# A recurrent and adapter-mix layer on eight cores: weight pieces sorted by kind of core, later row tiles transposed by transfers, the two programs swapped in place

## The edit

The weights are laid out in memory in twelve equal pieces of 2048 columns, eight with k and v and four with r of two blocks, in an order of their own for each kind of core. For even cores the order is the one of before. For odd cores the eight k and v pieces come first; the four r pieces are issued in slots 13, 21, 29 and 37. All tiles from the third chunk on are transposed by transfers; those of the third chunk are taken in slots 8, 9, 10, 12 and later ones two slots earlier than before. The fifth to ninth row tile of odd cores waits for pieces 2 to 6. Rows 2 and 3 are issued once row 0 has landed. FIRST is placed in the `If`, SECOND in the `Else`.

```diff
-FIRST = Half(0, 5, 3, 6, [2, 3, 4, 5, 5], list(range(12, 38, 2)) + [44, 52, 60], [32, 36],
+KV = [("kv", eb) for eb in range(NB)]
+R = [("r", i) for i in range(NB // 2)]
+FIRST = Half(0, 5, 3, 6, KV[0:3] + R[0:1] + KV[3:4] + R[1:2] + KV[4:6] + R[2:3] + KV[6:8] + R[3:4],
+             [2, 4, 6, 7, 7], list(range(12, 38, 2)) + [44, 52, 60], [], [32, 36],
...
-SECOND = Half(5, 3, 3, 2, [2, 3, 4, 5, 5],
+SECOND = Half(5, 3, 3, 2, KV + R, [2, 3, 4, 5, 6],
               [13, 17, 21, 25, 29, 33, 37, 40, 43, 46, 49, 51, 54, 57, 60, 62],
-              [54, 58],
+              [13, 21, 29, 37], [54, 58],
...
 def tr_slot(t):
     c, tb = divmod(t, TPC)
-    return 4 + tb if c == 1 else NB * (c - 1) + 2 * tb
+    if c == 1:
+        return 4 + tb
+    if c == 2:
+        return (8, 9, 10, 12)[tb]
+    return NB * (c - 1) - 2 + 2 * tb
 def by_transfer(t):
     c, tb = divmod(t, TPC)
-    return c >= 2 and tb < 3
+    return c >= 2
...
-    def load_kv(e, eb):
-        e.dma_start(out=w_kvr[:, eb * W_EB: eb * W_EB + 2 * D],
-                    in_=d_w[eb, :, 0:2 * D]).then_inc(q_w[eb], 16)
-
-    def load_r(e, i):
-        e.dma_start(
-            out=w_kvr[:].rearrange("p (b c) -> p b c", c=W_EB)
-            [:, 2 * i:2 * i + 2, 2 * D:W_EB],
-            in_=d_w[2 * i:2 * i + 2, :, 2 * D:W_EB].rearrange("b p c -> p b c")
-        ).then_inc(q_wr[i], 16)
+    def load_w(e, i):
+        e.dma_start(out=w_kvr[:, i * W_POS:(i + 1) * W_POS], in_=d_w[i]).then_inc(q_w[i], 16)
...
+        if not half.w_at:
+            for i in range(N_W_SHARED, N_W):
+                load_w(e, i)
         e.wait_ge(t_warm, 1)
...
+            if n in half.w_at:
+                load_w(e, half.w_at[n])
...
     def either(e, program):
-        with e.If(e.partition_id() % 2 == 1):
+        with e.If(e.partition_id() % 2 == 0):
+            program(e, FIRST)
+        with e.Else():
             program(e, SECOND)
-        with e.Else():
-            program(e, FIRST)
...
         def _(e):
-            for t in range(TPC):
-                load_rows(e, t, t)
+            load_rows(e, 0, 0)
+            load_rows(e, 1, 1)
+            e.wait_ge(q_x[0], 16)
+            load_rows(e, 2, 2)
+            load_rows(e, 3, 3)
             either(e, sync_program)
```

More of the change, by code:

```diff
@@ L35, with __init__ @@
 N_CST = 122
-W_EB = 3 * D
+N_W = NB + NB // 2
+W_POS = 2 * D
+N_W_SHARED = 8
 class Half:
-    def __init__(self, n_warm, n_main, lead, ring_from, x_after, mix_slots, wo_slots, ahead, rest):
+    def __init__(self, n_warm, n_main, lead, ring_from, weights, x_after, mix_slots, w_slots,
+                 wo_slots, ahead, rest):
         self.n_warm = n_warm
@@ L51, in __init__ @@
         self.ring_from = ring_from
+        self.weights = weights
         self.x_after = x_after
+        self.w_at = {slot: N_W_SHARED + i for i, slot in enumerate(w_slots)}
         self.mix_at = {slot: u for u, slot in enumerate(mix_slots)}
@@ L57, in __init__, with kv_pos, r_pos @@
         self.n_rest = len(rest)
+    def kv_pos(self, eb):
+        return self.weights.index(("kv", eb))
+    def r_pos(self, i):
+        return self.weights.index(("r", i))
     def cols(self, m):
@@ L66, in xnt_slot @@
     def xnt_slot(self, c):
-        return c - self.n_warm if c >= self.n_warm else self.n_main + c % 2
+        if c >= self.n_warm:
+            return c - self.n_warm
+        return c if c == 2 else self.n_main + (c + c // 3) % 2
     def tiles(self):
@@ L109, in tile_at @@
 def tile_at(slot, last):
[L111 to L114, removed]
+    for t in range(TPC, last):
+        if tr_slot(t) == slot:
             return t
@@ L141, in build_program @@
     d_xt = nc.dram_tensor("xt", [D, TOK], F32, kind="ExternalInput").ap()
-    d_w = nc.dram_tensor("w", [NB, P, W_EB], F32, kind="ExternalInput").ap()
+    d_w = nc.dram_tensor("w", [N_W, P, W_POS], F32, kind="ExternalInput").ap()
     d_wo = nc.dram_tensor("wo", [2, P, 4 * D], F32, kind="ExternalInput").ap()
@@ L150, in build_program @@
     sb = lambda name, shape, dt: es.enter_context(nc.sbuf_tensor(name, shape, dt))
-    w_kvr = sb("w_kvr", [P, NB * W_EB], BF16)
+    w_kvr = sb("w_kvr", [P, N_W * W_POS], BF16)
     w_o = sb("w_o", [P, NB * D], BF16)
@@ L195, in build_program @@
     q_x = [sem(f"q_x{i}") for i in range(N_ROWS)]
-    q_w = [sem(f"q_w{i}") for i in range(NB)]
-    q_wr = [sem(f"q_wr{i}") for i in range(NB // 2)]
+    q_w = [sem(f"q_w{i}") for i in range(N_W)]
     q_wo = [sem(f"q_wo{i}") for i in range(2)]
@@ L315, in tensor_program @@
         e.wait_ge(q_w[1], 16)
-        product(pk[1], w_kvr, W_EB, rows, 0, HC)
+        product(pk[1], w_kvr, W_POS, rows, 0, HC)
         transposes(3, head_bank[3], last_head_bank)
-        product(pv[1], w_kvr, W_EB + D, rows, 0, HC)
+        product(pv[1], w_kvr, W_POS + D, rows, 0, HC)
         e.wait_ge(a_head, 1)
@@ L322, in tensor_program @@
         product(pv[0], w_kvr, D, rows, HC, CH).then_inc(t_v, 1)
-        product(pk[1], w_kvr, W_EB, rows, HC, CH).then_inc(t_k, 1)
-        product(pv[1], w_kvr, W_EB + D, rows, HC, CH).then_inc(t_v, 1)
+        product(pk[1], w_kvr, W_POS, rows, HC, CH).then_inc(t_k, 1)
+        product(pv[1], w_kvr, W_POS + D, rows, HC, CH).then_inc(t_v, 1)
         for c in range(half.n_chunk):
@@ L331, in tensor_program @@
                     e.wait_ge(q_tr[0], 32 * (c - 1))
-                    e.wait_ge(q_tr[1], 16 * (c - 1))
+                    e.wait_ge(q_tr[1], 32 * (c - 1))
             for eb in range(NB):
                 n = NB * c + eb
+                kv = half.kv_pos(eb)
                 if n >= 2:
                     if c == 0:
-                        e.wait_ge(q_w[eb], 16)
+                        e.wait_ge(q_w[kv], 16)
                     e.wait_ge(a_k, n - 1)
-                    product(pk[n % 2], w_kvr, eb * W_EB, rows).then_inc(t_k, 1)
+                    product(pk[n % 2], w_kvr, kv * W_POS, rows).then_inc(t_k, 1)
                     if n == LATE:
@@ L342, in tensor_program @@
                     e.wait_ge(v_kv, n - 1)
-                    product(pv[n % 2], w_kvr, eb * W_EB + D, rows).then_inc(t_v, 1)
+                    product(pv[n % 2], w_kvr, kv * W_POS + D, rows).then_inc(t_v, 1)
                 if m >= 0:
+                    r = half.r_pos(eb // 2)
                     if m == 0 and eb % 2 == 0:
-                        e.wait_ge(q_wr[eb // 2], 16)
+                        e.wait_ge(q_w[r], 16)
                     if NB * m + eb >= 2:
                         e.wait_ge(a_r, NB * m + eb - 1)
-                    product(pr[n % 2], w_kvr, eb * W_EB + 2 * D, rows).then_inc(t_r, 1)
+                    product(pr[n % 2], w_kvr, r * W_POS + eb % 2 * D, rows).then_inc(t_r, 1)
                 t = tile_at(n, half.tiles())
@@ L702, in gpsimd_opening @@
         e.wait_ge(q_x[0], 16)
-        load_kv(e, 0)
+        load_w(e, 0)
         scale_and_shift(e, 0)
-        load_kv(e, 1)
+        load_w(e, 1)
         scale_and_shift(e, 1)
-        load_kv(e, 2)
+        load_w(e, 2)
         scale_and_shift(e, 2)
-        load_r(e, 0)
+        load_w(e, 3)
         scale_and_shift(e, 3)
[L711 to L718, removed]
+        for i in range(4, N_W_SHARED):
+            load_w(e, i)
     def gpsimd_program(e, half):
@@ L791, in blocks @@
         return w.reshape(NB, P, NB, P).transpose(0, 3, 2, 1).reshape(NB, P, D)
-    w = np.ascontiguousarray(np.concatenate(
-        [blocks(L0_attn_Wk), blocks(L0_attn_Wv), blocks(L0_attn_Wr)], axis=2))
+    wk, wv, wr = blocks(L0_attn_Wk), blocks(L0_attn_Wv), blocks(L0_attn_Wr)
+    part = {("kv", eb): np.concatenate([wk[eb], wv[eb]], axis=1) for eb in range(NB)}
+    part.update({("r", i): np.concatenate([wr[2 * i], wr[2 * i + 1]], axis=1)
+                 for i in range(NB // 2)})
+    w = [np.ascontiguousarray(np.stack([part[name] for name in half.weights]))
+         for half in (FIRST, SECOND)]
     wo = np.ascontiguousarray(
@@ L822 @@
         xt = np.zeros((D, TOK), np.float32)
-        part = x[b, 0:TOK] if h == 0 else x[b, TOK:SEQ]
-        xt[:, TOK - part.shape[0]:] = part.T
-        in_maps.append({"x": np.ascontiguousarray(x[b]), "xt": xt, "w": w, "wo": wo,
+        own = x[b, 0:TOK] if h == 0 else x[b, TOK:SEQ]
+        xt[:, TOK - own.shape[0]:] = own.T
+        in_maps.append({"x": np.ascontiguousarray(x[b]), "xt": xt, "w": w[h], "wo": wo,
                         "wsel": wsel, "cst": cst, "identb": identb})
```

## The program it belongs to

```python
xn = layernorm(x)                       # x: 4 x 4096 x 1024, float32
k = xn @ Wk.T;  v = xn @ Wv.T;  r = sigmoid(xn @ Wr.T)
kv = k * v
# along the sequence, per channel:
#   wkv[t] = state + exp(time_first) * kv[t]
#   state  = exp(-exp(time_decay)) * state + kv[t]
s = (r * wkv) @ Wo.T
g = silu(xn @ Wm.T + bias)              # Wm, bias: 8 of 32 adapters, mixed by 8 weights
return x + s * g
```

## Where the time went without the edit

| what | value |
|---|---|
| time, median of 3 runs | 400.7 us (399.32 to 416.75) |
| the profiled execution's own time | 398.89 us |
| its span, slowest core (core 3, SECOND) | 397.2 us |
| spans of odd cores 1, 3, 5, 7 | 395.5, 397.2, 397.0, 396.8 us |
| spans of even cores 0, 2, 4, 6 | 388.6, 391.4, 389.6, 389.3 us |
| core 3, PE busy | 374.1 us (94%) |
| core 3, PE idle for weights / for the first rows | 9.4 us / 6.9 us |
| core 1, 5, 7, PE idle for weights | 8.0, 8.6, 8.3 us |
| core 0, 2, 4, 6, start of PE | after 13.9, 13.1, 13.6, 13.2 us |
| core 0, 2, 4, 6, PE idle for weights | 2.1, 3.1, 3.1, 2.4 us |
| core 3, share of DMA time, 20 to 60 us | 1.03 |
| core 3, the same, 60 to 90, 90 to 120, 120 to 150 us | 0.83, 0.88, 0.90 |
| core 3, the same, 200 to 250 us | 0.54 |
| core 3, transposing transfers, issue to landing | 3.1 / 6.2 / 10.1 us (min, median, max) |
| core 3, weight pieces, the same | 8.0 / 16.2 / 39.4 us |
| core 3, scan on DVE for a slot, and the multiplication before it | 1285 ns, 687 ns |
| core 3, statistics of a row tile on DVE | 2 x 684 ns |

### Profiler output for the unedited kernel

One profiled execution on the slowest core, in us unless ns is written; L12 is line 12 of the kernel. 1 busy time (PEld: TensorE's weight loads), 2 busy tenths in 40 slices (PEclk: granted clock), 3 DMA queues, 4 the chain that ended last, 5 costly groups with the idle time before them and its releaser, 6 DMA issues.

```text
span 397.2 us, 6318 instructions; the slowest of 8 cores (388.6 to 397.2 us)
## 1 busy us (share of the span) xinstructions
PE 374.1 (94%) x1894; PEld 170.3 (43%) x1894; DVE 254.7 (64%) x428; ACT 128.8 (32%) x177; POOL 66.2 (17%) x131
## 2 busy tenths in 40 slices
PE   3794979999999999999999999999999999999995
PEld 1461434444444444444444444444444444444443
DVE  2553478887787777777887777766666533444433
ACT  1431335344343353353334333332122322221121
POOL 1541133231231131232122111200100000000000
PEclk9998889999999999999999999999999999999999
DMA  6999995998879788979929517795910154444522
GB/s 191 189 187 184 203 253 155 215 210 153 175 177 185 132 190 185 165 163 189 174 75 166 106 26 134 130 234 141 175 40 1 40 155 149 154 139 160 158 82 87
DMA packets 35834, 59.84 MB, mean 151 GB/s; under 512 B 21072, under 2 KB 21328, under 8 KB 33488
## 3 DMA queue, kind: packets, MB, share of 16 engines
q0 software_dynamic: 4832, 25.17, 36.9%
q1 hardware_dynamic: 11664, 29.37, 23.2%
q10 hardware_dynamic: 19296, 4.82, 8.5%
HBM read 73.50 MB, written 6.29 MB: 201 GB/s over the span
## 4 chain that ended last, share of the span: by engine, by line
PE 86%; DMA 9%; POOL 2%; DVE 1%; issue 1%; ACT 0%; DVEq 0%; POOLq 0%; ACTq 0%
PE pv L281 35%; PE pk L281 26%; PE pk L377 10%; PE pr L281 10%; DMA w_kvr<-w 8%; PE pm L294 2%; DMA outr<-x 1%; PE pt L275 1%; DVE s_st L407 1%; POOL w_kvr L693 1%; POOL s_rstd L681 0%; POOL w_kvr L689 0%; ACT xn L550 0%; DVE y_sb L532 0%; POOL s_nmr L684 0%
## 5 line engine op out<-in xcount | busy, mean ns | idle before, releaser
L281 PE MATMUL pk<-xnt,w_kvr 128*128 128x512 bf16 (+1 forms) x528 | 123.8, 378 | 9.4 <-DMA w_kvr<-w 9.4
L281 PE MATMUL pv<-xnt,w_kvr 128*128 128x512 bf16 (+1 forms) x528 | 122.8, 376 | 0.0
L471 DVE TENSOR_TENSOR_SCAN y_sb<-s_dec,carry,kv_sb 128x512 f32<-128x512 f32 x64 | 82.2, 1285 | 5.5 <-DVE kv_sb L464 0.5
L281 PEld LDWEIGHTS pk<-xnt,w_kvr 128*128 128x128 bf16 x528 | 50.0, 98 | 72.2 <-issue 20.5
L281 PEld LDWEIGHTS pv<-xnt,w_kvr 128*128 128x128 bf16 x528 | 52.1, 99 | 60.4 <-issue 3.1
L464 DVE TENSOR_TENSOR kv_sb<-k_sb,pv 128x512 f32<-128x512 f32 x64 | 44.0, 687 | 40.7 <-PE pv L281 39.0
L581 ACT COPY k_sb<-pk 128x512 f32<-128x512 f32 x64 | 37.5, 586 | 91.3 <-PE pk L281 88.3
L377 PE MATMUL pk<-xnt,w_m 128*128 128x512 bf16 x192 | 45.4, 379 | 0.0
L281 PE MATMUL pr<-xnt,w_kvr 128*128 128x512 bf16 x192 | 45.4, 379 | 0.0
L281 PE MATMUL pv<-outr,w_o 128*128 128x512 bf16 (+1 forms) x192 | 44.5, 375 | 0.0
L613 ACT ACTIVATE k_sb<-pk,s_bias 128x512 f32<-128x512 f32 x24 | 16.5, 688 | 62.4 <-PE pk L377 62.4
(11 more groups left out here) (56 smaller groups left out, 184.1 us busy)
## 6 DMA issues: line engine op xcount, KB each, us to landing
wst<-wsel POOLq DMA_DIRECT2D x16, 1024.0 KB, 9.5
outr<-x SPq DMA_DIRECT2D x20, 512.0 KB, 8.0
w_kvr<-w POOLq DMA_DIRECT2D x12, 512.0 KB, 16.2
xbuf<-x SPq DMA_DIRECT2D x12, 512.0 KB, 8.5
xbuf<-xt SPq DMA_DIRECT2D x24, 256.0 KB, 3.2
yt<-kv_sb SPq DMA_DIRECT2D x12, 256.0 KB, 2.2
yt<-y_sb SPq DMA_DIRECT2D x11, 256.0 KB, 2.2
w_o<-wo POOLq DMA_DIRECT2D x2, 1024.0 KB, 14.0
```

The costliest lines, as they stand in the source:

```text
L281: mm = e.matmul(bank[:, lo:hi], weights[:, base + db * P: base + (db + 1) * P], moving[:, db * CH + lo: db * CH + hi], start=(db == 0), st ...
L471: e.tensor_tensor_scan(out=y_sb[n % 2][:, 1:1 + CH], data0=s_dec[:, eb:eb + 1].broadcast_to((P, CH)), data1=kv_sb[n % 2][:], initial=carry ...
```

## Measured

The changed kernel is slower: 442.2 us median of 4 runs (427.93 to 458.56) against 400.5 us, ratio 1.078 of the comparable runs (95% interval 1.058 to 1.097). The profiled execution took 427.93 us, its slowest span 426.2 us. Cores now scatter widely: core 2 took 386.6 us in one run and 456.9 us in another, in which core 3 beside it took 398.9 us. Even cores of the kernel before stayed within 387.6 to 392.2 us in 14 of 17 runs made for comparison later; in one of the others two of them took 404 and 407 us.

What follows compares the result with a forecast made beforehand. Odd cores set the end, with TensorE gapless after the first chunk. An 8.4 us earlier second chunk plus 2.7 us of transposes, less 2 us, leaves 9.1 us; from 399.6, about 390.5 us (384.5 to 396).

Steps and rivals of the forecast that it cites:

- The sum: Odd cores: 8.4 us from an earlier second chunk plus 2.7 us from six tiles, less 2 us, leaves 9.1 us.
- The case against the forecast: Warm chunks: transposes, r pieces, adapter loads meet; 8 us late in all, late start over 5.3 us: 399 us, no gain.
- No weight wait: First chunk of odd cores: with the eight k and v pieces alone in front, the waits of 5.78 and 3.31 us vanish.
- The regular slots: First chunk of odd cores: start at 30.96 us; second chunk then at 53.5 us, 8.4 us earlier than before.
- The late start: Swapped programs move it onto odd cores: regular slots begin at 30.96 us, 5.3 us after core 3 before.
- Even cores were to end near 384 us: Even cores: start earlier, become bound by the same weights, lose three transposes, and end near 384 us.
- The reason given: For even cores near 384 us: they start earlier, become bound by the same weights and lose three transposes.

## Review

### Why the prediction was wrong

The prediction was 390.5 us (384.5 to 396); the kernel takes 442.2 us in the median and is 7.8% slower in the runs that compare. The main cause is the transposing part of the change: four transposing transfers per chunk instead of three, closer together. A transposing transfer that shares the DMA engines with an adapter load (1 MB, issued by GpSimd) takes many times longer than alone, and the change put more of these transfers, closer together, among those loads. On the slowest core one was in flight for 37.6 us, TensorE stood still for 25.9 us before the third chunk, and two such transfers fill 69 us of the chain of work. Made alone in the kernel before, this part brought cores 0 to 3 from 390 and 397 us to 416 and 411 us (even and odd). With this part put back and the rest of the change kept, the large loss was gone: 386 us on even cores and 400 us on odd ones. With the adapter loads cut to 1/64 of their bytes and everything else as changed, the kernel took 395.5 us with no wait for a transposing transfer.

It is not the only cause of pile-ups. With the transposing part put back, ScalarE still waited for transfers 19.0 and 13.9 us on two odd cores, where it never did before. With the r pieces moved early as well, one odd core still had a transfer of 33.7 us and took 410.5 us. What in the rest of the change brings this about on odd cores stays open.

How far the slowdown goes can be read from the records of single DMA packets in the changed kernel's trace. A tile's transfer takes 1.4 us from its first to its last packet when nothing else is in flight. While 71 to 171 packets of GpSimd's loads pass, it takes 4.6 to 11.2 us, and while 289 to 402 pass, 22 to 29 us. Where three or four transfers, several loads and row loads meet, they take 29 to 54 us together. In such a stretch (core 0, 110 to 114 us) most 256-byte packets take 0.63 or 1.25 us instead of 0.018 us, as long as one or two of the 8192-byte load packets of 0.624 us.

The end of the slowest core's pile-up shows it most plainly. From 106.2 to 110.8 us only five load packets of 8192 bytes (0.62 us) and six row packets of 4096 bytes (0.17 us) are left besides the transposing ones. They follow one another, overlapping by 0.02 us at most: a load packet, a row packet, a 256-byte packet of 0.018 us, and again, 0.79 to 0.86 us for a round. In that time more than a dozen transposing packets start within 0.04 us of each other, and 90 of 128 last 0.77 to 0.87 us or twice as long, so one such round or two. Once the last of the eleven is gone, 412 transposing packets pass in 0.8 us, none longer than 0.033 us. So a few packets of other queues, one at a time, held up a transposing transfer as a whole. That they sat on one engine is my reading; the records do not name the engine. That one queue's packet follows another's in turn agrees with the Trainium skill, "DMA: Bandwidth & Descriptors", section "Queues, rings and completion order": each engine goes round the queues that have work for it and changes at the end of a packet.

It isn't the packet size: the same adapter loads in packets of 2048 bytes left odd cores at 429 us. The Trainium skill, "Advanced Engine Details and Errata", section "X-Bar Transpose (TRN2)", calls transposing transfers as fast as regular ones. That does not hold here. One alone moves 256 KB in 1.4 us, 187 GB/s, where row packets of 4096 bytes in 0.172 us would make 381 GB/s on 16 engines (an estimate from these two figures), and beside the adapter loads it is many times slower still.

The pile-up seems to feed itself. A load that is in the way is slowed as well (an adapter load of 1 MB landed after 26.0 us, where the median before was 9.5 us), so the next ones meet it. ScalarE waits for the transfer two tiles back before it normalizes, and with it wait the copies of k (16.3 and 12.0 us on the slowest core). That the pile-up feeds itself is argued from these waits; no run isolates it.

Point by point:

- The sum took 2.7 us off for six tiles that TensorE no longer transposes, and put 2 us against it for row tiles of the third chunk that are wanted earlier. The 2.7 us hold for TensorE and are beside the point. The step weighed what leaves TensorE and put nothing for what one more transfer, closer to the others, costs. On the slowest core the third chunk then started 25.9 us late. The kernel before already showed 3.1 to 10.1 us from issue to landing for a transfer that takes 3.1 us when alone, and that was the warning.
- The case against the forecast named the right place (transposes, r pieces and adapter loads meet) but priced it at 8 us, from a DMA share of 0.83 to 0.90, as if late loads added up. The runs showed a collapse: in 52 us of the slowest core the share rose from 0.93 to 1.14 while the rate fell from 190 to 145 GB/s. This is the step that failed most.
- No weight wait was expected on odd cores. Right: none is left; before it was 8.0 to 9.4 us.
- The regular slots were to start at 30.96 us and the second chunk at 53.5 us, 8.4 us earlier than before. The late start was smaller than priced (29.35 us), but the second chunk started at 56.96 us on the slowest core, about 4.9 us earlier than before. Between the two TensorE has 4.1 us of short waits, nearly all for normalized row tiles. The row loads wait for weight pieces, and with the weights in time they are what arrives last (the chain has a weight piece of 10.0 us and then a row load of 12.0 us between 22.8 and 44.9 us).
- Even cores were to end near 384 us. Right wherever no pile-up struck: 385.6 us with the transposing part put back, 384 us with the adapter loads cut. The reason given held too: TensorE started after 5.7 to 7.7 us instead of 13.1 to 13.9 us, and waited 4.4 to 5.1 us for weights instead of 2.1 to 3.1 us.
- The rest of the change gains nothing in time. With the transposing part put back, odd cores took 390.8 to 413.0 us, 400.2 us in the median, against 396.7 us before; with their r pieces also issued early, the kernel was even with the one before (1.002). Cores 1 and 3 then stayed within 389.8 to 399.3 us in 11 runs and in the profiled one ScalarE no longer waited for transfers on them, which points to the late r pieces as part of it. But the two runs were on different chips, and with the early r pieces cores 5 and 7 still reached 403.1 to 410.5 us in four runs. How much of the rest lies in GpSimd's late entry into its own program (7.80 to 14.33 us without work on odd cores) stays open: no run isolates it.

### What to carry to other kernels

A transposing transfer is not priced by its bytes or by what it takes off TensorE: look at its time from issue to landing against its time alone, and at which loads are in flight when it starts. Go by the longest and not by the median: on core 2 of the kernel before, the median was 3.1 us, as when alone, and the longest 7.3 us, and with the transposing part alone that core took 404 to 437 us. Two remedies suggest themselves that no run here tried: one more buffer between such a transfer and the engine that waits for it, or large loads kept out of its window. A DMA share that rises while GB/s falls is the sign to look for.

### What the runs showed of the hardware that was not expected

- One transposing transfer of 256 KB: 1.4 us alone, 4.6 to 6.5 us while 71 to 121 packets of 8192 bytes pass (a 1 MB load is 128 of them), 37.6 us from issue to landing on the slowest core. Row loads hurt far less: with the adapter loads cut, the transfers of the odd cores' warm chunks took 1.3 to 3.3 us with up to 76 row packets among them.
- One packet of another queue at a time is enough to hold up a whole transposing transfer: its packets lasted 0.77 to 0.87 us or twice that beside it, and at most 0.033 us right after.
- The slowdown works both ways: one adapter load took 26.0 us, one r piece 20.2 us.
- The same kernel scattered by 70 us on one core (386.6 to 456.9 us) without any change in its work. With the adapter loads cut, even cores took 382.5 to 386.1 us in the six runs that compare.
